# Attention's DVE order, first loads, transpose banks and last pass rearranged in a decoder layer on eight cores

**Profile.** How to read it: one execution, slowest core, us unless ns; L and a number is a source line. 1 busy time by engine, 2 the same in 40 slices (tenths; PEclk the granted TensorE clock), 3 DMA queues, 4 the chain that set the end, 5 groups by cost and what they waited for, 6 DMA issues and landing times.

```text
span 1599.5 us, 20866 instructions; the slowest of 8 cores (1596.9 to 1599.5 us)
## 1 busy us (share of the span) xinstructions
PE 1519.2 (95%) x7424; PEld 649.6 (41%) x7424; DVE 730.7 (46%) x1261; ACT 398.3 (25%) x460; POOL 101.5 (6%) x182
## 2 busy tenths in 40 slices
PE   4999999999999899899999999999999999999995
PEld 2443333333333344444444444444444444444442
DVE  0354666676666534452235422245222255222387
ACT  0103777777777301511100011000010100101100
POOL 4000000000000000021100011100111000110000
PEclk9999999999999999999999999999999999999998
DMA  9940110101102992067740477720677701777122
GB/s 179 161 71 14 27 27 14 27 14 27 27 1 73 243 159 53 14 107 113 111 66 1 66 112 111 112 35 1 98 111 112 115 1 17 111 112 116 27 106 106
DMA packets 37906, 119.97 MB, mean 75 GB/s; under 512 B 3504, under 2 KB 11824, under 8 KB 35888
## 3 DMA queue, kind: packets, MB, share of 16 engines
q0 software_dynamic: 31776, 98.68, 39.0%
q1 hardware_dynamic: 6032, 19.97, 3.5%
HBM read 208.91 MB, written 8.39 MB: 136 GB/s over the span
## 4 chain that ended last, share of the span: by engine, by line
PE 82%; DVE 7%; issue 5%; ACT 3%; DMA 2%; POOL 0%; DVEq 0%; ACTq 0%; POOLq 0%
PE Bk L537 38%; PE Bk L571 14%; PE Pq L198 7%; PE Bk L451 6%; PE Po L322 5%; PE Ps L305 4%; ACT ExpT L360 3%; PE Bk L182 3%; PE Bk L189 3%; DMA Xf<-x 2%; DVE X L636 1%; DVE Tmp L633 1%; DVE ExpT L378 1%; DVE Stat L486 1%; DVE Sh L258 1%
## 5 line engine op out<-in xcount | busy, mean ns | idle before, releaser
L360 ACT ACTIVATE ExpT<-Ps 128x1024 bf16<-128x1024 f32 (+1 forms) x320 | 296.4, 939 | 100.9 <-PE Ps L305 100.1
L537 PE MATMUL Bk<-Xb,Wu 128*128 128x512 bf16 x1408 | 318.2, 379 | 0.0
L537 PE MATMUL Bk<-Xb,Wg 128*128 128x512 bf16 x1408 | 318.2, 379 | 0.0
L571 PE MATMUL Bk<-Wd,At 128*128 128x512 bf16 x1408 | 304.9, 379 | 1.3 <-DVE Tmp L633 1.3
L604 DVE SCALAR_TENSOR_TENSOR At<-Bk,Su,Gs 128x512 bf16<-128x512 f32 x88 | 66.1, 751 | 443.9 <-PE Bk L537 440.9
L581 ACT ACTIVATE Gs<-Bk,Sg 128x512 bf16<-128x512 f32 x88 | 60.6, 688 | 763.2 <-PE Bk L537 763.2
L571 PEld LDWEIGHTS Bk<-Wd,At 128*128 128x128 bf16 x1408 | 137.6, 98 | 167.9 <-issue 2.2
L537 PEld LDWEIGHTS Bk<-Xb,Wu 128*128 128x128 bf16 x1408 | 137.8, 98 | 165.8
L537 PEld LDWEIGHTS Bk<-Xb,Wg 128*128 128x128 bf16 x1408 | 137.7, 98 | 165.6
L322 PE MATMUL Po<-ExpT,Vst 128*128 128x512 bf16 (+3 forms) x768 | 164.4, 330 | 25.1 <-DVE AoT L395 14.5
L633 DVE TENSOR_TENSOR Tmp<-Bk,SdB 128x512 f32<-128x512 f32 x128 | 88.1, 689 | 89.4 <-PE Bk L571 89.3
(11 more groups left out here) (63 smaller groups left out, 734.4 us busy)
## 6 DMA issues: line engine op xcount, KB each, us to landing
Wg<-wg POOLq DMA_DIRECT2D x44, 512.0 KB, 8.5
Wu<-wu POOLq DMA_DIRECT2D x44, 512.0 KB, 11.2
Wd<-wd POOLq DMA_DIRECT2D x44, 512.0 KB, 5.6
Xf<-x POOLq DMA_DIRECT2D x16, 512.0 KB, 52.7
Wq<-wq POOLq DMA_DIRECT2D x16, 512.0 KB, 5.1
X<-xt SPq DMA_DIRECT2D x4, 2048.0 KB, 30.6
Wo<-wo POOLq DMA_DIRECT2D x4, 2048.0 KB, 25.0
out<-X SPq DMA_DIRECT2D x8, 1024.0 KB, 4.0
```

Source lines behind the costliest of these rows:

```text
L360: a.activation(ExpT[:, (n % R) * 1024:(n % R + 1) * 1024].rearrange("p (e c) -> p e c", c=512)[:, :, 0:w2], Ps[n % 2][:].rearrange("p (e c ...
L537: mm = t.matmul(out[:], w[:, dc * 128:(dc + 1) * 128], Xb[:, dc * NO + th * 512: dc * NO + (th + 1) * 512], start=(dc == 0), stop=(dc == 15))
L571: mm = t.matmul(Bk[4 + k % 4][:], At[s][:, tt * 128:(tt + 1) * 128], Wd[s][:, fq * 512:(fq + 1) * 512], start=(s == 0), stop=(s == GRP - 1))
```

**Timings so far.**

| what | value |
|---|---|
| time, median of 3 runs | 1601.4 us (1601.22 to 1624.46) |
| the profiled execution | 1601.18 us |
| its span on the slowest core (core 7) | 1599.5 us |
| TensorE (PE) busy | 1519.2 us, 95% |
| VectorE (DVE) busy | 730.7 us, 46% |
| ScalarE (ACT) busy | 398.3 us, 25% |
| TensorE busy, 160 to 330 us (attention) | 157.86 of 170 us |
| TensorE busy, 640 to 650 us, granted clock | 7.19 of 10 us, 0.83 |
| DMA share and rate, 20 to 30 us | 1.07, 167 GB/s |
| share of the chain that ended last: PE, DVE, ACT, DMA | 82%, 7%, 3%, 2% |

**Computes.**

```python
# x: [4, 2048, 2048] f32; 32 query heads, 8 key/value heads, head size 64
q, k, v = heads(x @ Wq), heads(x @ Wk), heads(x @ Wv)
q, k = rope(q), rope(k)
s = q @ repeat(k).T / sqrt(64)                  # causal mask, softmax over keys
o = softmax(where(causal, s, -max)) @ repeat(v)
x = layernorm(x + o @ Wo)                       # no gain, no bias, eps 1e-5
# feed-forward, hidden size 5632, weights int32 0..255 with a scale per row
gate = silu(x @ ((wq_gate - 128) * s_gate).T)
up   = x @ ((wq_up - 128) * s_up).T
x = layernorm(x + (gate * up) @ ((wq_down - 128) * s_down).T)
```

**Modification.** The first loads of keys' weights, values' weights and the first 512 tokens of x come in eight pieces instead of four, and the tables of cosines and sines, which were the first thing on the other DMA queue, wait until half of the x pieces have landed. In attention VectorE does the normalisation of the pair before directly after the first mask, then all masks of units 1 to 5, then the rotation of the next queries; before, masks and rotation were interleaved. Some value products of the second half move by one or two units. In the last pair, where there are no next queries, TensorE makes 15 of the 16 matmuls of the output projection's first tile at those places; the loads of the residual x wait for the first piece of `Wo`. The transposes of tile tt go to the banks of tile tt and tt - 1 instead of tt and tt + 1, with other waits, and ScalarE and VectorE do the copies of tile tt - 2 before, not after, their work on tile tt. In the last layernorm ScalarE does the final scale and shift instead of VectorE, except half of the last tile, and the last tile's store is split in two. Declarations of semaphores, shapes of inputs and the host's reshapes are left out of the diff.

```diff
@@ -49,8 +49,8 @@
 NM = len(MASKED)
 R = 8
 
-PV_AT = {5: [0], 6: [1, 2], 7: [3, 4], 8: [5], 12: [6, 7], 13: [8, 9], 14: [10, 11], 15: [12, 13],
-         16: [14], 17: [15], 18: [16], 19: [17]}
+PV_AT = {5: [0], 6: [1, 2], 7: [3, 4], 8: [5], 12: [6, 7], 13: [8], 14: [9, 10], 15: [11],
+         16: [12, 13], 17: [14], 18: [15, 16], 19: [17]}
 Q_STEP = {1: (0, 0), 2: (0, 4), 3: (0, 8), 4: (0, 12), 8: (1, 0), 9: (1, 4), 10: (1, 8), 11: (1, 12)}
 
 SEQ = [(0, 0), (1, 0), (0, 1), (1, 1)] + [(c, th) for c in range(2, NH) for th in range(2)]
...
@@ -201,22 +202,22 @@
             return mm
 
         def pe_kv(t):
-            for pc in range(4):
-                dcs = range(4 * pc, 4 * pc + 4)
+            for pc in range(8):
+                dcs = range(2 * pc, 2 * pc + 2)
                 t.wait_ge(s_wk[pc], 16)
-                t.wait_ge(s_x[pc], 16)
+                t.wait_ge(s_x0[pc], 16)
                 for j in range(4):
                     mm = pe_k(t, 0, j, dcs)
-                    if pc == 3:
+                    if pc == 7:
                         mm.then_inc(s_k, 1)
                 t.wait_ge(s_wv[pc], 16)
                 for tt in range(4):
                     mm = pe_v(t, 0, tt, 4 + tt, dcs)
-                    if pc == 3:
+                    if pc == 7:
                         mm.then_inc(s_v, 1)
             for nb in (1, 2):
                 for pc in range(4):
-                    t.wait_ge(s_x[4 * nb + pc], 16)
+                    t.wait_ge(s_x[4 * (nb - 1) + pc], 16)
                     for tt in range(4):
                         if pc == 0:
                             t.wait_ge(s_vcp, 4 * (nb - 1) + tt + 1)
...
@@ -345,6 +346,12 @@
                         mm = pe_q(t, p + 1, b, Pq[b][:], range(dc, dc + 4))
                         if dc == 12:
                             mm.then_inc(s_q, 1)
+                    if u in Q_STEP and p == NP - 1 and Q_STEP[u][0] == 1:
+                        dc = Q_STEP[u][1]
+                        if dc == 0:
+                            t.wait_ge(s_wo[0], 16)
+                            t.wait_ge(s_rope, 3 * 48)
+                        pe_wo_tile(t, 0, 0, range(dc, min(dc + 4, 15)))
             pe_pv(t, NP - 1, 18)
             pe_pv(t, NP - 1, 19)
 
@@ -398,17 +405,13 @@
         def dve_attn(v):
             for p in range(NP):
                 dve_mask(v, p, 0)
-                dve_mask(v, p, 1)
                 if p >= 1:
                     dve_norm(v, p - 1, 1)
-                dve_mask(v, p, 2)
-                dve_mask(v, p, 3)
+                for u in range(1, 6):
+                    dve_mask(v, p, u)
                 if p < NP - 1:
                     dve_q_in(v, p + 1, 0, Pq[0][:])
-                dve_mask(v, p, 4)
-                if p < NP - 1:
                     dve_q_out(v, p + 1, 0)
-                dve_mask(v, p, 5)
                 dve_norm(v, p, 0)
                 if p < NP - 1:
                     dve_q_in(v, p + 1, 1, Pq[1][:])
@@ -421,16 +424,22 @@
         def pe_tr(t, tt):
             t.wait_ge(s_xn, tt + 1)
             for hf in range(2):
-                bank = WBANK[(tt + hf) % 8]
-                if hf == 0 and tt >= 1:
-                    t.wait_ge(s_xba, tt)
-                if hf == 1 and tt < 7:
-                    t.wait_ge(s_res, 24 + tt + 2)
+                bank = WBANK[(tt - hf) % 8]
+                if hf == 1 and tt == 0:
+                    t.wait_ge(s_res, 24)
+                if hf == 1 and tt >= 1:
+                    t.wait_ge(s_xbv, tt)
                 for i in range(8):
                     dc = 8 * hf + i
                     mm = t.transpose(Pt[bank][:, i * 128:(i + 1) * 128],
                                      Xn[tt % 2][:, dc * 128:(dc + 1) * 128], Ident[:])
                 mm.then_inc(s_tp, 1)
+
+        def pe_wo_tile(t, fq, tt, dcs):
+            for dc in dcs:
+                mm = t.matmul(Bk[WBANK[tt]][:], AoT[:, dc * NO + tt * 128: dc * NO + (tt + 1) * 128],
+                              Wo[fq][:, dc * 512:(dc + 1) * 512], start=(dc == 0), stop=(dc == 15))
+            return mm
 
         def pe_wo(t):
             t.wait_ge(s_const, 32)
@@ -440,22 +449,22 @@
                     t.wait_ge(s_wo[fq], 16)
                 if k == 0:
                     t.wait_ge(s_norm, 31)
-                    t.wait_ge(s_rope, 3 * 48)
                 if k == 2:
                     t.wait_ge(s_e, NU * NP)
                 if k == 4:
                     t.wait_ge(s_norm, 32)
                 if fq >= 1:
                     t.wait_ge(s_res, k - 7)
-                for dc in range(16):
-                    mm = t.matmul(Bk[WBANK[tt]][:], AoT[:, dc * NO + tt * 128: dc * NO + (tt + 1) * 128],
-                                  Wo[fq][:, dc * 512:(dc + 1) * 512], start=(dc == 0), stop=(dc == 15))
-                mm.then_inc(s_y, 1)
+                if k == 31:
+                    t.wait_ge(s_xba, 1)
+                pe_wo_tile(t, fq, tt, range(15 if k == 0 else 0, 16)).then_inc(s_y, 1)
                 if fq == 3 and tt >= 2:
                     pe_tr(t, tt - 2)
 
         def act_wo(a):
             for tt in range(NT):
+                if tt >= 2:
+                    act_xb(a, tt - 2)
                 a.wait_ge(s_ag, tt + 1)
                 a.activation(Sd1[:, tt:tt + 1], Mv[:, 2 * tt + 1:2 * tt + 2], AF.Sqrt,
                              bias=np.float32(EPS), scale=np.float32(1.0)).then_inc(s_sq, 1)
@@ -466,15 +475,13 @@
                     a.wait_ge(s_y, 24)
                 a.activation(Xn[tt % 2][:], X32[:, tt * D:(tt + 1) * D], AF.Identity,
                              bias=Nb[:, tt:tt + 1], scale=Rstd[:, tt:tt + 1]).then_inc(s_xn, 1)
-                if tt >= 2:
-                    act_xb(a, tt - 2)
             act_xb(a, 6)
             act_xb(a, 7)
 
         def act_xb(a, tt):
             a.wait_ge(s_tp, 2 * tt + 2)
             a.copy(Xb[:].rearrange("p (d t) -> p d t", t=NO)[:, 8:16, tt * 128:(tt + 1) * 128],
-                   Pt[WBANK[(tt + 1) % 8]][:].rearrange("p (d t) -> p d t", t=128)).then_inc(s_xba, 1)
+                   Pt[WBANK[(tt - 1) % 8]][:].rearrange("p (d t) -> p d t", t=128)).then_inc(s_xba, 1)
 
         def dve_xb(v, tt):
             v.wait_ge(s_tp, 2 * tt + 1)
@@ -494,6 +501,9 @@
         def dve_rstd(v, n, tt):
             v.wait_ge(s_sq, 8 * n + tt + 1)
             v.reciprocal(Rstd[:, tt:tt + 1], Sd1[:, tt:tt + 1]).then_inc(s_rs, 1)
+            v.wait_ge(s_rs, 8 * n + tt + 1)
+            v.scalar_tensor_tensor(Nb[:, tt:tt + 1], Mv[:, 2 * tt:2 * tt + 1], -1.0,
+                                   Rstd[:, tt:tt + 1], ALU.mult, ALU.mult).then_inc(s_nb, 1)
 
         def dve_deq(v, w, s_w, n, s_done):
             v.wait_ge(s_w, 16 * n)
@@ -516,12 +526,9 @@
                 if fq < 3:
                     continue
                 dve_mean(v, 0, tt, k + 1)
-                dve_rstd(v, 0, tt)
-                v.wait_ge(s_rs, tt + 1)
-                v.scalar_tensor_tensor(Nb[:, tt:tt + 1], Mv[:, 2 * tt:2 * tt + 1], -1.0,
-                                       Rstd[:, tt:tt + 1], ALU.mult, ALU.mult).then_inc(s_nb, 1)
                 if tt >= 2:
                     dve_xb(v, tt - 2)
+                dve_rstd(v, 0, tt)
                 if tt in (1, 3):
                     dve_deq_gu(v, tt // 2)
             dve_xb(v, 6)
@@ -541,18 +548,18 @@
 
         def pe_ffn(t):
             for q, (c, th) in enumerate(SEQ):
-                if q == 0:
-                    t.wait_ge(s_xbv, 4)
-                    t.wait_ge(s_xba, 4)
-                if q == 1:
-                    t.wait_ge(s_xbv, 6)
-                    t.wait_ge(s_xba, 5)
+                if q < 2:
+                    t.wait_ge(s_xbv, 4 + q)
+                    t.wait_ge(s_xba, 4 + 2 * q)
                 if q == 2:
                     t.wait_ge(s_xbv, 8)
                     t.wait_ge(s_xba, 8)
                 pe_gu(t, q, Wg[c % 3], s_dg, s_silu, Bk[2 * (q % 2)], s_g)
                 if q == 0:
                     pe_tr(t, 6)
+                if q < 2:
+                    t.wait_ge(s_xbv, 5 + q)
+                    t.wait_ge(s_xba, 5 + 2 * q)
                 pe_gu(t, q, Wu[c % 3], s_du, s_a, Bk[2 * (q % 2) + 1], s_u)
                 if q == 0:
                     pe_tr(t, 7)
@@ -583,13 +590,10 @@
                 a.wait_ge(s_ag, 8 + tt + 1)
                 a.activation(Sd1[:, tt:tt + 1], Mv[:, 2 * tt + 1:2 * tt + 2], AF.Sqrt,
                              bias=np.float32(EPS), scale=np.float32(1.0)).then_inc(s_sq, 1)
-
-        def dve_final(v, tt):
-            dve_rstd(v, 1, tt)
-            v.wait_ge(s_rs, 8 + tt + 1)
-            xs = X32[:, tt * D:(tt + 1) * D]
-            v.tensor_scalar(xs, xs, Mv[:, 2 * tt:2 * tt + 1], Rstd[:, tt:tt + 1],
-                            ALU.subtract, ALU.mult).then_inc(s_o, 1)
+                a.wait_ge(s_nb, 8 + tt + 1)
+                xs = X32[:, tt * D + (D // 2 if tt == NT - 1 else 0):(tt + 1) * D]
```

(56 more changed lines are left out.)

**Estimate beforehand.** TensorE, busy for 95% of the span, was taken to bound the kernel. Gains of 4 (start), 17 (attention), 4 (last pair), 6 (transposes) and 7 (end) sum to 38 us, less 2 for overlap: 1565 us, range 1555 to 1580.

**After the run.** The edit saved 2.9% of the run time.

The changed kernel takes 1555.54 us, median of five runs; the kernel before, in the same job, 1601.40 us. One of the five runs took 1839.41 us, with four cores at a mean granted clock of 0.82 to 0.83; this slow state also came up in runs of the kernel before and is left out of the ratio. The ratio is 0.9707 with an interval of 0.9678 to 0.9737: 2.9% faster. The profiled execution took 1554.81 us, with a span of 1553.2 us on core 3.

What follows compares the result with a forecast made beforehand.

Steps and rivals of the forecast that it cites:

- start: First loads: after the last x piece an eighth of the first block is left instead of a quarter, about 4 us gained.
- attention: Pairs of heads: waits for the normalised output and late mask go nearly whole, 1.1 us in each of 15 pairs, 17 us.
- last pair: Last pair of attention: its holes are partly filled by the projection's matmuls if Wo lands in time, 4 us more.
- transposes: Transposes: 6.3 us of waits for ScalarE's copies and about 1.5 us of low clock, of which 6 us come back.
- end: Last group: VectorE 1.35 us per tile lighter, seven tiles give 7 us; splitting the last tile gives half a microsecond.
- the 2 us taken off for overlap: Whole kernel: 2 us subtracted from the 38 us sum of gains for what overlaps.
- 1.1 us in each of 15 pairs, 17 us: Attention: gain from waits of 0.9 us for the normalised output and 0.65 for a late mask, a few tenths held back.
- as many bytes must land before the last x piece as before: Start: loads fill the DMA engines, so early matmuls gain nothing by themselves; the last piece was put at 46.36 us.
- The rival that would have left the kernel near 1580 us: Attention: second normalisation over a microsecond late for unit 6 in each pair, taking most gain; within 2% had 0.29.

**Why the prediction was right on the direction and too small on the size.**

The forecast was 1565 us, 36 us less than before, in a range of 1555 to 1580. The gain is 46 us (1601.40 to 1555.54). The median is at the very edge of the range, and the ratio of 0.9707 times the 1601.4 us of before is 1554.5, just outside it. Term by term, forecast and measured: start 4 and -1.8 us, attention 17 and 28.2, last pair 4 and 3.6, transposes 6 and 8.4, end 7 and 7.8; the 2 us taken off for overlap had nothing to answer to them. So attention is the term that put the forecast off, and the start, which came out 5.8 us below its forecast, hid a part of the miss.

**The main cause: VectorE's order in attention, and the places of the value products.** TensorE's list sets the end, and in each pair of heads it stopped three times: for the normalised output that frees its accumulators, for the last mask of the first half, and late in the pair for ScalarE's exponentials. From attention's first scores to the last pair it took 374.8 us before and 346.6 after, 28.2 us less, of 46.3 us between the two spans. With VectorE's old order alone put back this stretch took 368.2 us (the kernel 1579.9 us); with the value products alone at their old units it took 353.2 us (1564.1 us). That is 21.6 and 6.6 us more than in the changed kernel, and their sum is the whole 28.2. The order is again two things that add up: with only the rotation put back between the masks the kernel took 1568.1 us and TensorE waited 15 times for a mask, 10.0 us; with only the second mask put back ahead of the normalisation it took 1568.9 us and waited 15 times for the normalised output, 13.0 us.

**The step that failed: "1.1 us in each of 15 pairs, 17 us".** It measured 28.2 / 15 = 1.9 us. Two things were wrong in it. First, 0.45 of the 1.55 us listed for the normalised output and the mask were held back for the normalisation of the first half coming late. It did not: in one pair of the trace after the change it ends at 298.62 us, and the value product that needs it starts at 299.00 behind other work. The order measured 21.6 / 15 = 1.44 us, 5 us more in all than the 1.1. Second, the prediction listed 0.5 us per pair of waits for exponentials and then gave nothing for them, although the change moves value products into just those units; the run that undid the move puts 6.6 us on it, 0.44 per pair.

That 1.55 came near 1.44 was in part luck. The 14.5 us of waits for the normalised output, which gave 0.9 per pair, include 2.8 and 1.25 us of the last pair; in the other pairs it is 10.4 / 14 = 0.74 us. On the other side a row of waits counts less than a stop costs. Over the stretch the three rows of waits are 10.4, 9.6 and 5.6 us before, 25.6 in all, and 1.0 us of them is left after; the stretch became 28.2 us shorter. TensorE's busy time in it fell too, from 348.37 to 345.10 us, for the same 1927 matmuls at a granted clock of 1.00. In the timeline, work that follows without a wait begins before the work ahead of it is put down as ended (a score row from 290.15 that lasts 0.29 us, the value products at 290.37), and behind a wait this overlap of 0.07 us is missing. In one pair the row says 0.64 us for the mask and the distance of the two score rows around it fell from 2.22 to 1.52 us, by 0.70; 0.76 us for the normalised output, and 1.57 fell to 0.76, by 0.81.

**The start: 4 us of gain forecast, about 2 us lost.** The prediction reasoned that as many bytes must land before the last x piece as before, so that the piece comes at the same time with less work left behind it. The first matmul did come at 8.95 us instead of 18.82, but the matmuls on the last x piece began at 51.51 instead of 46.36, and attention at 146.1 us instead of 144.0 (medians of eight cores). The part on the work left held in kind and not in size: from the last x piece to attention it was 96.9 us and is 94.7 (medians), 2.2 less. Timeline of TensorE after the change:

```profile
41.21 3.57 PE L183 MATMUL Bk<-Xf,Wk 128*128 128x512 bf16 x8 [5.73 <-DMA Xf<-x]
...
51.51 1.89 PE L183 MATMUL Bk<-Xf,Wk 128*128 128x512 bf16 x8 [1.18 <-DMA Xf<-x]
53.90 1.89 PE L190 MATMUL Bk<-Wv,Xf 128*128 128x512 bf16 x8 [0.51 <-DMA Wv<-wv]
56.71 3.61 PE L190 MATMUL Bk<-Wv,Xf 128*128 128x512 bf16 x16 [0.92 <-DMA Xf<-x]
```

The step that failed is "as many bytes must land before the last x piece as before", and with it the rate taken as given: the piece came 4.7 us later (medians 51.4 and 46.7). The bytes are not the same. The queue takes turns between keys' weights, x and values' weights, so behind the last x piece only the last piece of values' weights is left, 512 KB of it with four pieces and 256 KB with eight; 256 KB more must land first, an estimated 1.5 us at the 170 GB/s of the kernel before. The tables had been moving in the first 8 us, when the queue of x and the weights alone reaches only 70 GB/s of the 190 seen with them; held back, they came at 24 to 40 us, between pieces that TensorE was waiting for. And the smaller pieces moved more slowly in most windows up to 48 us. With four pieces and late tables the last x piece was at 47.5 us and attention began at 144.7, with eight pieces and the tables at once at 50.8 and 145.8. So the piece count is the larger share of the delay. How much of it reached the start of attention stays open: these two were made in another job than the changed kernel, the same start came 2 us later in a third job, and cores differ by up to 3 us. In the time of the kernel neither was seen: 1553.7 and 1554.7 us. What is sure is that none of the traces with eight pieces began attention before 144.2 us, so the forecast gain of 4 us did not come.

The Trainium skill, Perfetto Trace Analysis, DMA Optimizations, says that splitting may help the whole finish sooner "If DMA engines are generally idle". Here their share was 1.06 to 1.11 from 8 to 56 us, and the split made the first matmul 2.4 to 2.9 us earlier and the last x piece some 4 us later; this agrees. The Trainium skill, DMA: Bandwidth & Descriptors, section Measured, gives a higher rate to larger transfers and advises at least 1 MiB. The runs point the same way between 512 KB and 256 KB as landed, 172 and 150 GB/s in 24 to 32 us; no run here made the pieces 1 MiB or more.

**The last pair: 4 us forecast, 3.6 measured.** The stretch from its fourth unit to the projection is 0.4 us shorter with 15 matmuls, 3.2 us, more in it. `Wo` came in time: the matmuls run from 502.89 without a wait.

**The transposes: 6 us forecast, 8.4 measured** (124.28 to 112.63 us, less the 3.2 us of matmuls that moved to the last pair). The mechanism was as described; the term was undersized because a part of the waits was held back and none came again. Timeline of TensorE before, where a copy is late:

```profile
644.51 1.61 PE L431 MATMUL Pt<-Ident,Xn 128*128 128x128 bf16 x16 [2.81 <-ACT Xb L476]
...
645.92 4.76 PE L451 MATMUL Bk<-Wo,AoT 128*128 128x512 bf16 x16
```

and after:

```profile
607.10 1.06 PE L434 MATMUL Pt<-Ident,Xn 128*128 128x128 bf16 x16
607.99 3.62 PE L440 MATMUL Bk<-Wo,AoT 128*128 128x512 bf16 x16
```

The same 16 transposes and 16 matmuls take 1.61 and 4.76 us behind the wait, where the granted clock of 640 to 650 us averages 0.83, and 1.06 and 3.62 without it. So this wait of 2.81 us cost 1.7 us more in clock; behind the other two, of 1.73 us each, 16 transposes and 16 matmuls took 1.05 and 3.62 us. The waits of 6.3 us and these 1.7 are 8.0 of the 8.4. This was read from the two traces; no run isolated it.

**The end: 7 us forecast, 7.8 measured** over the feed-forward and the tail. TensorE's last matmul ended at 1583.47 us, 16.0 us before the end of the span, and ends now at 1543.36, 9.8 us before it; the other 1.6 us lie ahead of it, where two waits for VectorE (1.3 us) are gone. VectorE and ScalarE after the change:

```profile
1546.64 0.26 DVE L498 BATCH_NORM_AGGREGATE Mv<-Stat 128x2 f32<-128x24 f32 x1
1547.00 0.20 ACT L591 ACTIVATE Sd<-Mv 128x1 f32<-128x1 f32 x1 [4.94 <-DVE Mv L498]
...
1547.65 0.81 DVE L651 TENSOR_SCALAR X<-X,Mv,Rstd 128x1024 f32<-128x1024 f32 x1
1547.83 1.24 ACT L595 ACTIVATE X<-X,Nb,Rstd 128x1024 f32<-128x1024 f32 x1 [0.62 <-DVE Nb L505]
...
1549.14 0.33 SPq L744 DMA_DIRECT2D out<-X  x1
```

VectorE was behind TensorE at the end because it did 1.35 us more per tile; ScalarE now does 2.1 us per tile in idle time. The half tile ends at 1549.07 on ScalarE and at 1548.46 on VectorE, so the split is not quite even. This too was read from the traces alone.

The rival that would have left the kernel near 1580 us, the first half's normalisation late for the accumulators by over a microsecond in each pair, did not happen: TensorE has no such wait in any pair. Its one wait left for a normalised output, 1.9 us in the last pair, is for the second half of the pair before.

**What to carry to other kernels.**

Where an engine works through a list in order and another waits for it, put first what the other waits for: one mask of 0.29 us ahead of a normalisation cost 10.8 us over 15 pairs, since it brought its own wait. When the waits of the bounding engine are short and many, add all of them up and ask of each whether the diff touches it, and compare distances between starts too, not only the idle time in brackets. The load here, which kept the DMA engines full, was not made faster by cutting it up; count the bytes that the queue puts ahead of the piece that matters, since finer turns between loads can add to them.

**What the runs showed of the hardware that was not expected.**

The loads that cast from f32 to bf16 on GpSimd's queue moved 65 to 74 GB/s in the first 8 us on most cores (up to 95 on some with four pieces), where with the tables on the other queue the same 8 us had 163 to 215 GB/s. Cast loads of 256 KB as landed moved 148 to 163 GB/s over the cores in 24 to 32 us, those of 512 KB 172 to 175. In the changed kernel the windows in which the uncast tables landed beside the cast loads, 24 to 32 and 32 to 40 us, had 204 to 257 GB/s over the cores, at a DMA share no higher (1.01 to 1.10).

The granted clock fell behind some gaps: in the kernel with four pieces and late tables a wait of 9.37 us for x was followed by 16 matmuls in 6.31 us instead of 3.61, and the clock of 32 to 40 us averaged 0.63 on that core. A shorter gap did not always do it: in the kernel before, the 16 matmuls behind a wait of about 2.4 us for the last x piece took 5.30 us on one core and 3.61 us on another. With eight pieces and the tables at once, where no wait for a load from 20 to 60 us was over 2.7 us on any core, it stayed at 1.00 in all windows to 56 us, and attention began no earlier for it.
